# Mask by TensorE in attention, decays' product in two fp32r parts, tanh for late SiLU, index transfers in order

**Trace summary.** The page is one execution under the profiler, slowest core; times in us unless marked ns, Lnnn a source line. Parts: engine busy times, 40 slices in busy tenths (PEclk is TensorE's granted clock), DMA queues, the critical chain, the costliest instruction groups (busy, mean ns, idle before and its releaser), DMA issues. The chain is left out here.

```text
span 599.7 us, 11381 instructions; the slowest of 8 cores (592.7 to 599.7 us)
## 1 busy us (share of the span) xinstructions
PE 468.6 (78%) x3920; PEld 344.7 (57%) x3920; DVE 415.8 (69%) x1368; ACT 319.8 (53%) x906; POOL 123.8 (21%) x127
## 2 busy tenths in 40 slices
PE   0667685696867799898866876968799899988677
PEld 0456454695632467666655556956675666756455
DVE  2496994584799577786687966857897677867321
ACT  3133993753862445668457964538715367576311
POOL 3001000660210033232400006702101232332100
PEclk9799999596997789999998996869999799999979
DMA  8853977000010300000000000000103000000000
GB/s 220 188 128 66 284 236 226 0 2 1 5 43 0 72 2 2 17 2 1 2 2 1 2 1 0 2 0 6 44 1 88 1 2 1 2 2 2 0 1 19
DMA packets 29993, 25.10 MB, mean 42 GB/s; under 512 B 17456, under 2 KB 28144, under 8 KB 29168
## 3 DMA queue, kind: packets, MB, share of 16 engines
q1 hardware_dynamic: 28560, 23.56, 14.8%
q10 hardware_dynamic: 1376, 0.80, 0.6%
HBM read 21.36 MB, written 3.00 MB: 41 GB/s over the span
## 5 line engine op out<-in xcount | busy, mean ns | idle before, releaser
L650 ACT ACTIVATE work<-work 128x128 f32<-128x128 f32 (+1 forms) x128 | 47.0, 443 | 0.0
L699 DVE CUSTOM_DVE_ANT_0 work<-psum_scores,causal 128x128 f32<-128x128 f32 (+1 forms) x128 | 37.8, 352 | 2.1 <-PE psum_scores L541 2.1
L1317 PE MATMUL bank<-g_w,work 128*128 128x512 f32 x56 | 29.7, 668 | 12.2 <-DVE work L1849 7.7
L1849 DVE TENSOR_TENSOR work<-work 128x110 f32<-128x110 f32 (+20 forms) x236 | 38.5, 239 | 0.1
L1205 POOL TENSOR_TENSOR work<-work,neg_half 128x4 f32<-128x4 f32 x16 | 16.5, 1030 | 97.5 <-DVE work L1931 97.5
L1702 DVE SCALAR_TENSOR_TENSOR work<-psum_scores,conv_w,work 128x253 f32<-128x253 f32 (+2 forms) x72 | 29.1, 474 | 9.7 <-ACT work L1528 9.6
L1169 POOL TENSOR_TENSOR work<-work 128x512 f32<-128x512 f32 x16 | 21.4, 1339 | 67.7 <-ACT work L1564 67.7
L1434 PE MATMUL bank<-o_w,work 128*128 128x256 f32 x128 | 30.9, 384 | 4.2 <-ACT work L1644 2.3
L248 PE MATMUL bank<-lut_one_hot,lut_diag 128*32 128x344 bf16 (+1 forms) x648 | 25.5, 314 | 10.4 <-DVE lut_one_hot L271 8.9
L1702 DVE SCALAR_TENSOR_TENSOR work<-bank,conv_w,work 128x253 f32<-128x253 f32 (+2 forms) x72 | 29.2, 472 | 5.2 <-ACT work L1528 4.9
L1651 ACT ACTIVATE work<-bank 128x512 f32<-128x512 f32 x16 | 9.6, 598 | 42.6 <-PE bank L1465 42.6
(11 more groups left out here) (259 smaller groups left out, 1253.1 us busy)
## 6 DMA issues: line engine op xcount, KB each, us to landing
qkv_w<-in_qkv_wT SPq DMA_DIRECT2D x1, 3072.0 KB, 24.1
lut_index_bf<-scratch_index SPq DMA_DIRECT2D x16, 172.0 KB, 4.9
gate_up<-in_gate_up SPq DMA_DIRECT2D x1, 2304.0 KB, 13.1
g_w<-in_g_wT SPq DMA_DIRECT2D x1, 2048.0 KB, 26.3
o_w<-in_o_wT SPq DMA_DIRECT2D x1, 2048.0 KB, 15.7
lut_index_bf<-scratch_index SPq DMA_DIRECT2D x12, 128.0 KB, 3.1
down<-in_down SPq DMA_DIRECT2D x1, 1152.0 KB, 17.2
work<-scratch_kk SPq DMA_DIRECT2D x8, 128.0 KB, 2.7
```

Of the source, the lines that this page charges most:

```text
L650: act.activation(cols, cols, ACT.Exp, bias=neg_max[u % 2][:, n:n + 1], scale=-1.0).then_inc(exp_done, 1)
L699: dve.tensor_tensor_reduce(dst, src, m, 1.0, 3.0e38, ALU.add, ALU.min, neg_max[u % 2][:, n:n + 1]).then_inc(masked, 1)
L1317: mm = pe.matmul(gate_bank[n], w["xnT"][:, k, chunk(c)], C["g_w"][:, k, g * 512:(g + 1) * 512], start=(k == 0), stop=(k == KD - 1))
L1849: dve.tensor_tensor(out, a, b, op).then_inc(inv_part[part], 1)
```

**Old kernel.**

| | us |
|---|---|
| median of 3 runs (lowest, highest) | 606.73 (599.61, 633.92) |
| the profiled execution | 601.48, span 599.7 |
| TensorE busy in the span | 468.6 (78%) |
| VectorE, ScalarE, GpSimd busy | 415.8, 319.8, 123.8 |
| second attention, 316 to 359: TensorE, VectorE, ScalarE busy | 33.44, 33.26, 34.70 of 43 |
| second delta units, 466 to 568: the same | 89.00, 68.79, 58.21 of 102 |
| L707, VectorE copies of probabilities | 21.9 for 32, 0.688 each |
| L1553, ScalarE scaling the triangle | 20.3 for 64 |
| L840, TensorE, fp32r, 256 columns, in the chain of waits | 12 in 1.60 |

**Reference program.**

```python
x = x + attention(layernorm(x))        # 32 heads of 8, 8 key heads, causal softmax, 256 tokens
x = x + experts(layernorm(x))          # shared SwiGLU plus the top 2 of 8, inner width 128
x = x + delta_rule(layernorm(x))       # 16 heads of 128, 4 key heads
x = x + lut_ffn(layernorm(x))          # weights are lut[idx], idx int32, inner width 688

# delta_rule, per token t and head:
qkv = silu(causal_conv4(x @ qkv_w.T)); q, k = l2norm(q), l2norm(k)
a = exp(log_sigmoid(x @ gk_w.T) / 16); b = sigmoid(x @ b_w.T)
S = S * a;  S = S + k (x) ((v - k.S) * b);  o = q.S
out = (rmsnorm(o) * silu(x @ g_w.T)) @ o_w.T
```

**Patch.**

- Start: the first index block is loaded ahead of the others, rounded by VectorE and stored from ScalarE's queue ahead of the projection weights; later blocks are loaded, stored and copied in turn.
- Attention: the causal mask is added by a bf16 matmul into the scores. VectorE takes only the maxima, three reductions a unit, and ScalarE exponentiates from PSUM; VectorE takes over the copy of the output.
- Experts, first sequence: the scaling of `o_w` is done in eight pieces in the stage, in place of one ahead of it. The scaling of late convolution weights by a half, and a rounded triangle, come behind.
- Delta rule: the log decays are split in two fp32r parts, each scaled into the triangle by ScalarE and multiplied; the bf16 mask matmul goes, GpSimd masks the decayed scores instead. Beta is folded into the inverse once, so GpSimd's beta product and VectorE's row scaling go. The second product of the 32 joins is replaced by a transpose. The late SiLUs become tanh with the product finished by VectorE.

```diff
-                for dst, src in qkv_loads:
-                    act.dma_start(dst, src).then_inc(qkv_loaded, 16)
...
+                store_index(0)
+                for dst, src in qkv_loads:
+                    act.dma_start(dst, src).then_inc(qkv_loaded, 16)
+                round_index(1)
+                store_index(1)
+                norm_copy(act, w, banks[0], xnT_psum, xnT_ready)
+                for c in range(2, 4):
                     round_index(c)
-                norm_copy(act, w, banks[0], xnT_psum, xnT_ready)
-                for c in range(n_tasks - 2, n_tasks):
-                    round_index(c)
+                    store_index(c)
...
+                load_index(0)
                 sp.dma_start(lut_ident[:, :], C["lut_ident_in"]).then_inc(lut_loaded, 16)
                 for q in range(QUADS):
                     sp.dma_start(lut[ROWS * q:ROWS * (q + 1), :],
                                  C["lut_in"][PASSES * q:PASSES * (q + 1)].rearrange("(a n) -> a n", a=1).broadcast_to([ROWS, PASSES])
                                  ).then_inc(lut_loaded, 16)
                 sp.dma_start(values[:, :], C["lut_values_in"]).then_inc(values_loaded, 16)
-                for c in range(2, n_tasks):
-                    load_index(c)
-                store_index(0)
+                load_index(1)
                 for c in range(n_tasks):
-                    if c + 1 < n_tasks:
-                        store_index(c + 1)
                     copy_index(c)
+                    if c + 2 < n_tasks:
+                        load_index(c + 2)
...
+                dve.wait_ge(index_loaded[0], 16 * len(tasks[0]["loads"]))
+                first = slice(*tasks[0]["raw"])
+                dve.tensor_copy(raw_bf[:, first], index[:, first]).then_inc(raw_ready, 1)
...
+        def score_first(u):
+
+            score_ready(u)
             if u:
-                pe.wait_ge(masked, 2 * GROUPS * (u - 1) + GROUPS * (rows + 1))
+                pe.wait_ge(first_exp, GROUPS * u)
             for a in range(2):
-                if rows:
-                    out, right = scores[:, (1 + a) * 512:(2 + a) * 512], keys[:, u, :, :]
-                else:
-                    out, right = scores[:, a * 2 * P:(a + 1) * 2 * P], keys[:, u, :, 0:P]
-                mm = pe.matmul(out.rearrange("p (e n) -> p e n", e=2), qT[:, 2 * u + a, rows * P:(rows + 1) * P], right,
-                               start=True, stop=True)
-            mm.then_inc(scores_mm, 1)
+                pe.matmul(first_scores[:, 2 * a:2 * a + 2, :], qT[:, 2 * u + a, 0:P], keys[:, u, :, 0:P],
+                          start=(a == 0), stop=False, skip_group_check=True)
+            pe.matmul(first_scores, C["ident_bf"], spread(mask, 1, GROUPS), start=False, stop=True,
+                      skip_group_check=True).then_inc(first_mm, 1)
+
+        def score_pair(u, a):
+
+            score_ready(u)
+            if 2 * u + a >= 3:
+                pe.wait_ge(pair_exp, 2 * (2 * u + a - 2))
+            elif 2 * u + a == 2:
+
+                pe.wait_ge(keys_dve, 2)
+                pe.wait_ge(keys_act, 2)
+            out = pair_scores(u, a)
+            pe.matmul(out, qT[:, 2 * u + a, P:SEQ], keys[:, u, :, :], start=True, stop=False, skip_group_check=True)
+            pe.matmul(out[:, :, P:SEQ], C["ident_bf"], spread(mask, 1, 2), start=False, stop=True,
+                      skip_group_check=True).then_inc(pair_mm, 1)
...
+        def exp_first(u):
+            act.wait_ge(first_max, u + 1)
+            if u >= 2:
+
+                act.wait_ge(probsT_mm, 3 * (u - 1))
             for j in range(GROUPS):
-                n = GROUPS * rows + j
-                cols = probs[u % 2][:, j, P:3 * P] if rows else probs[u % 2][:, j, 0:P]
-
-                act.wait_ge(masked, 2 * GROUPS * u + n + 1)
-                act.activation(cols, cols, ACT.Exp, bias=neg_max[u % 2][:, n:n + 1],
-                               scale=-1.0).then_inc(exp_done, 1)
+                act.activation(probs[u % 2][:, j, 0:P], first_scores[:, j, :], ACT.Exp, bias=neg_max[u % 2][:, j:j + 1],
+                               scale=-1.0).then_inc(first_exp, 1)
+
+        def exp_pair(u, a):
+            act.wait_ge(pair_max, 2 * u + a + 1)
+            for e in range(2):
+                j = 2 * a + e
+                act.activation(probs[u % 2][:, j, P:3 * P], pair_scores(u, a)[:, e, :], ACT.Exp,
+                               bias=neg_max[u % 2][:, GROUPS + j:GROUPS + j + 1], scale=-1.0).then_inc(pair_exp, 1)
...
-        for u in range(units + 2):
-            if 0 < u < units:
-                exponentials(u, 0)
-            if 1 <= u <= units:
-                act.wait_ge(probsT_mm, 3 * u)
-                if u >= 3:
-                    act.wait_ge(pv_mm, u - 2)
-                act.activation(probsT[(u - 1) % 2].rearrange("p j b n -> p (j b n)")[:, 8 * P:12 * P], banks[5][:],
-                               ACT.Copy).then_inc(probsT_act, 1)
-            if 0 < u < units:
-                exponentials(u, 1)
-            if u >= 2:
-                act.wait_ge(pv_mm, u - 1)
-                act.activation(outT[:, u - 2, :], banks[6][:, 0:SEQ], ACT.Copy).then_inc(outT_ready, 1)
+        exp_pair(0, 0)
+        exp_pair(0, 1)
+        for u in range(1, units + 1):
+            if u < units:
+                exp_first(u)
+                exp_pair(u, 0)
+            act.wait_ge(probsT_mm, 3 * u)
+            if u >= 3:
+                act.wait_ge(pv_mm, u - 2)
+            act.activation(probsT[(u - 1) % 2].rearrange("p j b n -> p (j b n)")[:, 8 * P:12 * P], banks[5][:],
+                           ACT.Copy).then_inc(probsT_act, 1)
+            if u < units:
+                exp_pair(u, 1)
...
-                dve.tensor_tensor_reduce(dst, src, m, 1.0, 3.0e38, ALU.add, ALU.min,
-                                         neg_max[u % 2][:, n:n + 1]).then_inc(masked, 1)
+                dve.wait_ge(first_exp, GROUPS * (u - 1))
+            dve.tensor_reduce(neg_max[u % 2][:, 0:GROUPS], first_scores, AX.X, ALU.min).then_inc(first_max, 1)
+
+        def pair_maxima(u, a):
+            dve.wait_ge(pair_mm, 2 * u + a + 1)
+            dve.tensor_reduce(neg_max[u % 2][:, GROUPS + 2 * a:GROUPS + 2 * a + 2], pair_scores(u, a), AX.X,
+                              ALU.min).then_inc(pair_max, 1)
+
+        def copy_out(u):
+            dve.wait_ge(pv_mm, u + 1)
+            dve.tensor_copy(outT[:, u, :], banks[6][:, 0:SEQ]).then_inc(outT_ready, 1)
...
-        if arrived:
-
-            act.wait_ge(*arrived["delta"])
-            act.activation(C["o_w"], C["o_w"], ACT.Copy, scale=C["norm_w"]).then_inc(arrived["folded"][0], 1)
...
+            if arrived and n < DH // 2:
+
+                act.wait_ge(*arrived["delta"])
+                heads = C["o_w"][:, 2 * n:2 * n + 2, :]
+                act.activation(heads, heads, ACT.Copy, scale=C["norm_w"]).then_inc(arrived["folded"][0], 1)
+        if arrived:
+            late = C["conv_w"][:, 2 * (LATE_STEP - 4):DH, :]
+            act.activation(late, late, ACT.Copy, scale=0.5).then_inc(arrived["folded"][0], 1)
+            act.activation(C["later_rounded"], C["later"], ACT.Copy).then_inc(arrived["folded"][0], 1)
...
+        def mask_scores(f):
+
+            pool.wait_ge(probs_ready, f + 1)
+            pool.affine_select(probsT[f % 2], probsT[f % 2], [[0, DREP], [1, P]], ALU.is_ge, 0.0, base=0,
+                               channel_multiplier=-1).then_inc(probs_masked, 1)
...
-        def beta_values(n):
-            g, c = units[n]
-            if n:
-
-                pool.wait_ge(delta_mm, n)
-            pool.wait_ge(v_ready, NT)
-            pool.tensor_tensor(rhs, spread(v_tok[:, c, g, :], 1, DREP), per_head(bg[:, c, DREP * g:DREP * (g + 1)]),
-                               ALU.mult).then_inc(bv_ready, 1)
-
-        beta_values(0)
...
-            pe.matmul(banks[0], C["later"], flat(g_incl), start=True, stop=False)
-            pe.matmul(bank4(banks[0]), C["ident_bf"], spread(C["before_bf"], 1, DREP),
-                      start=False, stop=True).then_inc(d_mm, 1)
+            pe.matmul(banks[0], C["later_rounded"], flat(g_incl[0]), start=True, stop=False)
+            pe.matmul(banks[0], C["later_rounded"], flat(g_incl[1]), start=False, stop=True).then_inc(d_mm, 1)
...
-            if f >= NT:
-
-                pe.wait_ge(u_ready, 3 * f)
-            else:
-
-                pe.wait_ge(sum_q_ready, DREP * (f + 1))
-            for r in range(DREP):
-                for left, right in PAIRS32:
-                    mm = pe.matmul(bank4(banks[5])[left, r, right], wt[right, r, left], u[right, r, right],
-                                   start=True, stop=True, skip_group_check=True)
-            mm.then_inc(u_mm, 1)
...
+                pe.wait_ge(state_ready, g + 1)
+                if n:
+                    pe.wait_ge(gatedT_ready, n)
+                pe.matmul(banks[6], kT[:, g, chunk(1)], flat(state), start=True, stop=True).then_inc(ks_mm, 1)
...
```

(122 more changed lines are left out.)

113 lines of the change are left out of this document (53 added, 60 removed).

**Predicted.** It took ScalarE to hold attention and TensorE the delta units, with idle waits at the start and before the experts. 7 + 4 + 4 + 16 + 7 - 2 - 3 = 33 us from 601.48 gave 568; predicted 569, between 552 and 586.

**Effect.** Change in run time: -4.2%.

The changed kernel took 577.93 us (median of 4 runs) against 604.48 us: a ratio of 0.9576, 95% interval 0.9477 to 0.9676. The profiled spans went from 599.7 to 574.4 us. The forecast was 569 us, from 601.48.

The account below looks back on a forecast made before the run.

Parts of the forecast that it names:

- the delta units: Delta units to the next layer, held by TensorE: 21 us less forecast, from 16 and 7 gained and 2 lost.
- The forecast's reason for it: Delta units: cheaper decays and a dropped join product take 1.5 us a unit off TensorE; two thirds show, 16 us.
- table loads and order: Delta units: four units without SiLU lose two 1.283 us loads each, state and its product move ahead; 7 us gained.
- The start: Start: VectorE idles 10.06 us for the first index block; putting it first in the queues takes 7 us off.
- Experts: Ahead of the first experts: ScalarE's 5.29 us wait for late weights and 3.71 us scaling go; 4 us counted.
- Attention: Attention, held by ScalarE: moving the output copy to nearly full VectorE gains 0.25 us for each of 16 units, 4 us.
- The early delta rule: Before the delta units: multiplication by beta and the split of the decays cost 3 us.
- The strongest way to the other side: Delta units: ScalarE's added scaling and GpSimd's masking become the chain, adding 2.5 us in each of 16; 608 us; slower 0.03.

**Why the forecast was right in direction and too large.**

The measured ratio is 0.9576, 26 us of 604; forecast were 33 us. The time lay in the forecast range of 552 to 586 us.

- **The main cause lies in the delta units**, which gained 20.7 us (226.6 to 205.8 over both sequences, medians of the cores); forecast were 21. With one fp32 decays product and its mask product, the second join product, SiLU at a unit's end, the state copied behind the squares and multiplied at the head of the next unit, and ScalarE's triangle scaling in its old place, all put back, the units took 226.8 us: nearly the whole gain is in these. Folding beta, which stayed, gave 1.3 us at most.
- **The forecast's reason for it was wrong, and that the sum came out near is luck.** It took 1.5 us a unit off TensorE, which was busy 89.0 of 102 us in one stretch of units, and let two thirds of that show, 16 us; table loads and order got 7 us. This step failed in both its factors. From the start of the decays to the start of the next work TensorE went from 1.18 to 0.57 us a unit; the join product, counted at its busy time of 7.0 us, had run between other small products and held TensorE only 0.16 us a unit (0.53 to 0.37). That is 12 us over sixteen units and not 24. Of it 4 us showed when each was undone alone: 2.5 for the decays with their mask (a net figure, as ScalarE's second scaling and GpSimd's masking went with them), 1.6 for the join. Where TensorE set the pace the time came back whole (steady intervals of 10.09 us grew by 0.61), in the first two intervals of a sequence and in the late ones it did not. With all pieces undone together 21.0 us came back against 16.9 for the single ones added; these 4.1 us belong to no single piece, and the old place of ScalarE's triangle scaling, never undone alone, may have its part, so TensorE's share is 8 us at most.
- **The larger share is the place of ScalarE's work.** Some units also take late convolution steps, whose SiLU needs a table load. SiLU at the unit's end cost 6.5 us, at the places of the tanh 1.9, with the same eight loads of 1.283 us. So the loads cost little where ScalarE would wait anyway, and much between the state's copy and the next exponential; tanh at the unit's end was not run. Copying the state ahead of the squares, and multiplying it before the next unit, is worth 6.3 us, 5.3 of it behind the last decayed scores of a sequence (4.4 in the second), where no next unit's work covers the wait. The forecast had 7 us for both, the runs show 12.8.
- The Trainium skill, "ScalarE: Activation LUTs", section "What ACT_TABLE_LOAD costs", has about 1283 ns for a load and about 1380 ns of drain, 2.66 us for every switch. The traces agree with the load (1.28 us in every row); the drain is not seen: the copy that ended at 504.37 us was followed by the load at 504.39 and the function at 505.68, so a switch took 1.3 us here.
- **The start missed.** Forecast were 7 us for VectorE's earlier first block; measured was +0.8 us. The block did come 5.3 us earlier (17.71 against 22.99 us on the profiled cores, 16.9 against 22.3 in the median), but every later one was loaded only behind the copy two blocks ahead, and waits of 7.4 us took the gain back. With all loads issued ahead (and one scaling moved in a later stage) these waits fell to 1.0 us, yet the first block and the projection weights came later (22.42 and 18.47 us), and attention began only 1.7 us earlier. The step that failed is the reading of one idle time as a gain, without asking when the later blocks come.
- **Experts: 4 us forecast, 1.9 measured.** The waits for the late weights were read on one core; on the profiled cores the first experts stage fell from 37.2 to 32.5 us. The median of eight cores fell only from 32.8 to 32.1.
- **Attention: 4 us forecast, 5.1 measured.** ScalarE set the pace before and after, idle 0.18 and 0.17 us a step. Steps between probability copies fell from about 3.8 to 3.33 us in the second sequence (316.67, 320.27, 323.60, 326.92 in the trace after). The output copy that left ScalarE had held it 0.26 us of this (331.54 to 331.81), as counted. The other half was not counted: the eight exponentials of a step, which now read PSUM, hold ScalarE 2.66 us in place of 2.87. VectorE, with three maxima of 0.68 us in place of eight masked passes, had room for the copy. No run undid any of this, so the split is read from the two timelines and not tested:

```profile
331.54 0.37 ACT L672 ACTIVATE work<-bank 128x256 f32<-128x256 f32 x1
331.81 1.27 ACT L650 ACTIVATE work<-work 128x128 f32<-128x128 f32 x4
```
```profile
322.19 1.14 ACT L677 ACTIVATE work<-psum_scores,work 128x128 f32<-128x128 f32 x4 [0.16 <-DVE work L725]
```

- **The early delta rule: +3 forecast, +5.7 measured.** The beta product is 1.23 us of VectorE in each sequence; in the kernels with one fp32 decays product the stretch from the inverse to the decayed scores is 0.8 us longer than before in the first sequence and no longer in the second. Uncounted were 1.27 us of second scaling ahead of the key copy, and in the first sequence products of the keys that took 3.66 us in place of 2.05, at a granted clock of 0.52. With the second scaling moved behind the SiLUs the stretch from the normalisation to the inverse fell by 1.9 us in the first sequence and 1.2 in the second, and the slow products were on 4 of 8 cores in place of 7. That the scaling costs this is shown; what else lowers the clock is not.
- **The two-part decays product gained nothing on the whole.** With one fp32 product in its place the units took 2.5 us more, and the early delta rule 131.3 us in place of 135.7; the ratio to before was 0.9565 against 0.9576. The forecast priced the split only where it gains.
- The strongest way to the other side, ScalarE's doubled scaling as the chain of every unit, did not come about: with one scaling and one product the units became longer, by 2.5 us.

**What to carry to other kernels.**

An expensive function or table load costs what it delays: look for the place where its engine waits for another anyway (here between the exponential and the delta copy), and first of all move what stands ahead of the operation that starts the next unit. Work taken from the busiest engine of interleaved units returns only in the intervals where that engine ends last; undo it alone and together before it is given the credit. What a small product holds its engine is read from the start of the next work, not from its busy time. Ordering a stage's transfers for the first consumer is worth something only if the last one doesn't come later, and an idle time read on one core should be looked up on the others, as should a clock.

**What was not expected of the hardware.**

From a sequence's third unit on, most intervals between units repeat to about 0.02 us on different cores and in different kernels (10.09, 11.07), so single pieces can be priced there when whole times scatter by several us. The products of the keys, the same instructions after the same 0.52 us of idle time, took 3.58 us at a granted clock of 0.54 on one core and 2.05 us at 1.00 on another of the same kernel; nothing here shows what made the clock differ. GpSimd's affine_select on 128x512 took 0.64 us, its product of the same size 1.34 us.
